# Masked embedding sums on one core: blocks and tail of the loads re-cut, masks by pairs in a ring of two, engines in loops

## The chip, the core and the metric

The kernel runs on one core of a Trainium2 chip. The metric is device time in microseconds (us). The kernel before takes 134.94 us, the median of three runs (134.66 to 135.19).

## The reference

`x0` is 1024 rows of 12500 integers, each 0 or 1; `W` is 12500 x 16, float32.

```python
m = (x0 > 0).astype(W.dtype)
s = m @ W                              # 1024 x 16
q = m @ jnp.sum(W * W, axis=-1)        # 1024
y = 0.5 * (jnp.sum(s * s, axis=-1) - q)
```

## The kernel before

The fields (12500) are the contraction. They are cut into 97 chunks of 128 partitions and 84 fields left over; chunk c holds field p x 97 + c on partition p, so a run of chunks is one contiguous row per partition. A chunk of x is 128 x 1024 int32, 512 KB. The host lays x out transposed; the last 8 chunks (the tail) are laid out apart by groups of batch tiles (a batch tile is 128 of the 1024 rows; `TILE_GROUPS` are tiles 0-3, 4-5, 6 and 7).

SP (the sync engine, from line 94) issues the loads on one queue: the weights, the 84 left rows, and then the 89 main chunks in five blocks of 15 and one of 14, alternating between the two buffers `x_half`. A block's load waits until all masks of the block before it in the same buffer are made (`mask_ready`). Seven tail pieces follow (line 113), and at the end the store of `y`. The last 84 rows of the weights come on ScalarE's queue, after GpSimd has zeroed their place.

VectorE (from line 130) first splits the weights into three bf16 parts, whose sum keeps float32 precision, and appends -0.5 x the row sum of squares as column 17, also in three parts: 3 x 17 = 51 columns per chunk. Then it turns x into bf16 masks, three chunks (3072 columns) at a time (`make_mask`, line 162). From the second block on each mask waits until TensorE has used the group that it overwrites (`mask_used`). After tail pieces 0 and 1, tiles 0-3 are complete: `close` waits for `acc_done`, adds the three parts out of PSUM (line 185), takes half the square (line 191) and sums 17 columns (line 194). Then it masks five more pieces and closes tiles 4-7.

TensorE (from line 205) multiplies, per chunk, eight mask tiles (stationary, 128 x 128) by the chunk's 51 columns, and accumulates each batch tile in a PSUM bank of its own. Five turns of 15 chunks are a loop with register addresses (line 226); the last block and the tail are written out.

Of the kernel before, what the change touches and what calls it, by code (L numbers as in the profile page):

```python
# [25 lines left out]
LAST = MAIN - TURNS * HALF  # L28
# [3 lines left out]
PIECES = [(0, 0, 4), (0, 4, 4), (1, 0, 8), (2, 0, 8), (3, 0, 4), (3, 4, 2), (3, 6, 2)]  # L32


def build(nc: bass.Bass, x: bass.AP, x_left: bass.AP, W: bass.AP, out: bass.AP):

    FIELDS, FACTORS = W.shape
    COLS = FACTORS + 1
    WHOLE = CHUNKS * P
    REST = FIELDS - WHOLE  # L40
    MAIN_GROUPS = TURNS * GROUPS + (LAST + GROUP - 1) // GROUP
    assert 0 < REST < P and 0 < LAST < HALF and GROUPS * GROUP == HALF

    w_rows = W[0:WHOLE, :].rearrange("(p c) f -> p c f", c=CHUNKS)

    with ExitStack() as ctx:
# [10 lines left out]
        w = sb("w", [P, CHUNKS + 1, FACTORS], F32)  # L57
        w_left = sb("w_left", [P, CHUNKS + 1, FACTORS], F32)
        w_sq = sb("w_sq", [P, CHUNKS + 1, FACTORS], F32)
        q = sb("q", [P, CHUNKS + 1], F32)  # L60
        q_half = sb("q_half", [P, CHUNKS + 1], F32)
        q_left = sb("q_left", [P, CHUNKS + 1], F32)
        wq_parts = sb("wq_parts", [P, CHUNKS + 1, PARTS, COLS], BF16)
# [5 lines left out]
        w_zeroed = sem("w_zeroed")  # L69
        w_loaded = sem("w_loaded")  # L70
        w_squared = sem("w_squared")
        rest_loaded = sem("rest_loaded")
        half_loaded = [sem(f"half_loaded{h}") for h in range(2)]
        piece_loaded = [sem(f"piece_loaded{n}") for n in range(len(PIECES))]
        prep_done = sem("prep_done")
        rest_ready = sem("rest_ready")
        mask_ready = sem("mask_ready")
        mask_used = sem("mask_used")
        acc_done = sem("acc_done")
# [4 lines left out]
        CLOSE_STEPS = 6  # L84
# [10 lines left out]
        def _(sp):  # L95
            sp.dma_start(w[:, 0:CHUNKS, :], w_rows).then_inc(w_loaded, 16)  # L96
            sp.dma_start(x_rest[0:REST, :], x_left).then_inc(rest_loaded, 16)  # L97
            for b in range(TURNS):
                if b >= 2:

                    sp.wait_ge(mask_ready, (b - 1) * GROUPS)
                at = b * HALF * BATCH
                sp.dma_start(x_half[b % 2][:, :], x[:, at:at + HALF * BATCH]).then_inc(half_loaded[b % 2], 16)  # L103
            sp.wait_ge(mask_ready, (TURNS - 1) * GROUPS)
            at = TURNS * HALF * BATCH
            sp.dma_start(x_half[TURNS % 2][:, 0:LAST * BATCH],
                         x[:, at:at + LAST * BATCH]).then_inc(half_loaded[TURNS % 2], 16)

            sp.wait_ge(mask_ready, TURNS * GROUPS)
            for n in range(len(PIECES)):  # L110
                a, size = piece_place(n)
                at = MAIN * BATCH + a
                sp.dma_start(x_half[(TURNS + 1) % 2][:, a:a + size], x[:, at:at + size]).then_inc(piece_loaded[n], 16)
# [5 lines left out]
        @block.scalar  # L119
        def _(act):  # L120
            act.wait_ge(w_zeroed, 1)
            act.dma_start(w[0:REST, CHUNKS, :], W[WHOLE:FIELDS, :]).then_inc(w_loaded, 16)

        @block.gpsimd
        def _(pool):
            nc.gpsimd.memset(w[:, CHUNKS, :], 0.0).then_inc(w_zeroed, 1)  # L126
            pool.wait_ge(w_loaded, 32)
            nc.gpsimd.tensor_tensor(w_sq[:, :, :], w[:, :, :], w[:, :, :], ALU.mult).then_inc(w_squared, 1)  # L128

        @block.vector  # L130
        def _(dve):
# [7 lines left out]
            dve.wait_ge(w_loaded, 32)  # L139
            nc.vector.tensor_copy(w_part(0), w[:, :, :]).then_inc(prep_done, 1)  # L140
            dve.wait_ge(prep_done, 1)
            nc.vector.tensor_tensor(w_left[:, :, :], w[:, :, :], w_part(0), ALU.subtract).then_inc(prep_done, 1)  # L142
            dve.wait_ge(prep_done, 2)
            nc.vector.tensor_copy(w_part(1), w_left[:, :, :]).then_inc(prep_done, 1)  # L144
            dve.wait_ge(prep_done, 3)
            nc.vector.tensor_tensor(w_part(2), w_left[:, :, :], w_part(1), ALU.subtract).then_inc(prep_done, 1)  # L146
# [8 lines left out]
            nc.vector.tensor_tensor(q_left[:, :], q_half[:, :], q_part(0), ALU.subtract).then_inc(prep_done, 1)  # L155
            dve.wait_ge(prep_done, 8)
            nc.vector.tensor_copy(q_part(1), q_left[:, :]).then_inc(prep_done, 1)  # L157
            dve.wait_ge(prep_done, 9)
            nc.vector.tensor_tensor(q_part(2), q_left[:, :], q_part(1), ALU.subtract).then_inc(prep_done, 1)  # L159
# [4 lines left out]
            dve.wait_ge(rest_loaded, 16)  # L164
            make_mask(mask_rest[0:REST, :], x_rest[0:REST, :]).then_inc(rest_ready, 1)

            for b in range(TURNS + 1):
                dve.wait_ge(half_loaded[b % 2], (b // 2 + 1) * 16)
                size = (HALF if b < TURNS else LAST) * BATCH
                for g in range(GROUPS):  # L170
                    if b >= 1:

                        dve.wait_ge(mask_used, (b - 1) * GROUPS + g + 1)
# [106 lines left out]
```

## Time and profile before

| | us |
|---|---|
| median of the runs | 134.94 |
| the profiled execution | 134.87 |
| its span | 133.1 |
| VectorE busy | 68.6 |
| TensorE matmuls busy | 39.4 |
| last instruction of VectorE ends | 131.25 |

The profile is that of one execution. Its span runs from the first instruction to the last; 1.8 us of the measured time lie outside it. Idle time of an engine is put down to what released it. PE is TensorE (PEld its weight loads), DVE is VectorE, ACT ScalarE, POOL GpSimd, SP the sync engine; a trailing q (SPq) is an engine's instruction sequencer. Matmuls are pipelined: the busy time of a run of them is from the first start to the last end.

### The profile page before, as it was taken

The page shows a single profiled execution, that of the slowest core. Times are in us where ns is not written, and L with a number is a line of the kernel's source. Part 1 is how long each engine was busy: PE and PEld are TensorE (multiplying, and loading weights), DVE is VectorE, ACT ScalarE, POOL GpSimd, SP SyncE. Part 2 cuts the span into 40 slices and gives each one's busy share as a digit, 9 for nine tenths or more (in the row PEclk, how much of TensorE's full clock was granted, in tenths as well). Part 3 has the DMA queues.
Part 4 walks back from the last instruction along what each step waited for, and adds up shares of the span by engine and source line. Part 5 has one row for each costly group of instructions (what it writes and reads, how often), then busy time and mean ns, then how long its engine had stood idle before and what let it go on. Part 6 is the DMA issues. An engine that isn't in the chain of part 4 may idle for free.

```text
span 133.1 us, 1795 instructions
## 1 busy us (share of the span) xinstructions
PE 39.4 (30%) x784; PEld 35.0 (26%) x784; DVE 68.6 (52%) x54; POOL 3.9 (3%) x6
## 2 busy tenths in 40 slices
PE   0000010077300077200476001772005750057731
PEld 0000010066300066200465001661005640046631
DVE  0299940599000698001993007970029920199893
POOL 0280000000000000000000000000000000000000
PEclk9999999999999999999999999999999999999975
DMA  4989796979797989889796979797979696999100
GB/s 137 503 351 536 314 572 295 572 314 554 332 540 332 536 351 499 388 369 517 314 572 295 572 314 554 332 554 332 521 327 534 293 552 283 416 426 387 47 2 1
DMA packets 2359, 52.05 MB, mean 391 GB/s; under 512 B 480, under 2 KB 736, under 8 KB 1204
## 3 DMA queue, kind: packets, MB, share of 16 engines
q1 hardware_dynamic: 2258, 52.00, 91.6%
q8 instruction: 2, 0.03, 0.1%
q10 hardware_dynamic: 98, 0.01, 0.0%
q14 instruction: 1, 0.01, 0.0%
HBM read 52.00 MB, written 0.00 MB: 391 GB/s over the span
## 4 chain that ended last, share of the span: by engine, by line
DMA 73%; DVE 22%; PE 2%; issue 1%; SPq 1%; DVEq 0%
DMA x_half<-x_dram 73%; DVE masks L162 21%; PE acc L208 2%; DVE sums L185 1%; DVE sums L191 0%; SPq L97 0%; SPq L96 0%; SPq L103 0%; DVE y L194 0%; DVEq L181 0%
## 5 line engine op out<-in xcount | busy, mean ns | idle before, releaser
L162 DVE TENSOR_SCALAR masks<-x_half 128x3072 bf16<-128x3072 int32 (+4 forms) x37 | 54.9, 1553 | 55.5 <-DMA x_half<-x_dram 55.5
L208 PE MATMUL acc<-wq_parts,masks 128*128 (+1 forms) x776 | 38.9, 220 | 72.6 <-DVE masks L162 72.6
L208 PEld LDWEIGHTS acc<-wq_parts,masks 128*128 128x128 bf16 x776 | 34.6, 120 | 76.9 <-issue 62.7
L208 PE MATMUL acc<-wq_parts,mask_rest 84*128 84x51 bf16 x8 | 0.5, 219 | 18.3 <-DVE mask_rest L162 18.3
L208 PEld LDWEIGHTS acc<-wq_parts,mask_rest 84*128 84x128 bf16 x8 | 0.4, 116 | 18.2 <-DVE wq_parts L159 18.2
L142 DVE TENSOR_TENSOR w_left<-w,wq_parts 128x1568 f32<-128x1568 f32 x1 | 4.3, 4266 | 0.0
L140 DVE CAST wq_parts<-w 128x1568 bf16<-128x1568 f32 x1 | 1.0, 980 | 5.7 <-DMA w<-W_dram 5.7
L128 POOL TENSOR_TENSOR w_sq<-w 128x1568 f32<-128x1568 f32 x1 | 3.6, 3588 | 4.9 <-DMA w<-W_dram 4.9
L146 DVE TENSOR_TENSOR wq_parts<-w_left,wq_parts 128x1568 bf16<-128x1568 f32 x1 | 1.8, 1794 | 0.0
L149 DVE TENSOR_REDUCE q<-w_sq 128x98 f32<-128x1568 f32 x1 | 1.8, 1777 | 0.0
L185 DVE TENSOR_REDUCE sums<-acc 128x68 f32<-128x204 f32 x2 | 0.7, 371 | 1.0 <-PE acc L208 1.0
L144 DVE CAST wq_parts<-w_left 128x1568 bf16<-128x1568 f32 x1 | 1.0, 978 | 0.0
L162 DVE TENSOR_SCALAR mask_rest<-x_rest 84x1024 bf16<-84x1024 int32 x1 | 0.8, 848 | 0.0
L159 DVE TENSOR_TENSOR wq_parts<-q_left,wq_parts 128x98 bf16<-128x98 f32 x1 | 0.6, 604 | 0.0
L191 DVE SCALAR_TENSOR_TENSOR sums<-sums 128x64 f32<-128x64 f32 x2 | 0.5, 226 | 0.1
L194 DVE TENSOR_REDUCE y<-sums 128x4 f32<-128x68 f32 x2 | 0.4, 224 | 0.1
L153 DVE CAST wq_parts<-q_half 128x98 bf16<-128x98 f32 x1 | 0.4, 386 | 0.0
L157 DVE CAST wq_parts<-q_left 128x98 bf16<-128x98 f32 x1 | 0.4, 386 | 0.0
L155 DVE TENSOR_TENSOR q_left<-q_half,wq_parts 128x98 f32<-128x98 f32 x1 | 0.4, 358 | 0.0
L151 DVE TENSOR_SCALAR q_half<-q 128x98 f32<-128x98 f32 x1 | 0.2, 211 | 0.0
L126 POOL MEMSET w<- 128x16 f32 x1 | 0.1, 112 | 0.3 <-POOLq L271 0.3
L271 POOL MEMSET const-float32-0.0<- 128x1 f32 x1 | 0.1, 101 | 0.2 <-issue 0.2
(3 smaller groups left out, 0.3 us busy)
## 6 DMA issues: line engine op xcount, KB each, us to landing
x_half<-x_dram SPq DMA_DIRECT2D x5, 7680.0 KB, 27.8
x_half<-x_dram SPq DMA_DIRECT2D x1, 7168.0 KB, 26.6
x_half<-x_dram SPq DMA_DIRECT2D x3, 1024.0 KB, 13.1
w<-W_dram SPq DMA_DIRECT2D x1, 776.0 KB
x_half<-x_dram SPq DMA_DIRECT2D x1, 512.0 KB, 15.8
x_rest<-left_dram SPq DMA_DIRECT2D x1, 336.0 KB
x_half<-x_dram SPq DMA_DIRECT2D x1, 256.0 KB, 16.0
x_half<-x_dram SPq DMA_DIRECT2D x2, 128.0 KB, 15.8
```

Source lines behind the costliest of these rows:

```text
L128: nc.gpsimd.tensor_tensor(w_sq[:, :, :], w[:, :, :], w[:, :, :], ALU.mult).then_inc(w_squared, 1)
L140: nc.vector.tensor_copy(w_part(0), w[:, :, :]).then_inc(prep_done, 1)
L142: nc.vector.tensor_tensor(w_left[:, :, :], w[:, :, :], w_part(0), ALU.subtract).then_inc(prep_done, 1)
L144: nc.vector.tensor_copy(w_part(1), w_left[:, :, :]).then_inc(prep_done, 1)
L146: nc.vector.tensor_tensor(w_part(2), w_left[:, :, :], w_part(1), ALU.subtract).then_inc(prep_done, 1)
L149: nc.vector.tensor_reduce(q[:, :], w_sq[:, :, :], AX_X, ALU.add).then_inc(prep_done, 1)
L153: nc.vector.tensor_copy(q_part(0), q_half[:, :]).then_inc(prep_done, 1)
L159: nc.vector.tensor_tensor(q_part(2), q_left[:, :], q_part(1), ALU.subtract).then_inc(prep_done, 1)
L162: return nc.vector.tensor_scalar(dst, src, 0.0, None, ALU.is_gt)
L185: nc.vector.tensor_reduce(sums[:, j:j + k, :], acc[:, j:j + k, 0:PARTS * COLS].rearrange("p j (t f) -> p j f t", t=PARTS), AX_X, ALU.add). ...
L191: nc.vector.scalar_tensor_tensor(out=half, in0=half, scalar=0.5, in1=half, op0=ALU.mult, op1=ALU.mult).then_inc(close_done, 1)
L208: return nc.tensor.matmul(acc[:, j, 0:PARTS * COLS], mask, weights, start=start, stop=stop, skip_group_check=True)
```

## The change

The left rows are padded from 84 to 96, and laid out over 128 partitions as two shares (64 rows x 2 and 32 rows x 4), inside the same tensor as x; the weights get 99 columns of chunks and come in one load over 128 partitions. The main part is 92 chunks: four blocks of 14 in turn, then blocks of 14, 8, 6, 4 and 4; the tail is 5 chunks in five pieces, by tiles 0-3, 4-5, 6, and tile 7 in 3 and 2 chunks. Masks are made two chunks at a time into a ring of two places; the tail's masks have a buffer of their own. VectorE makes the masks of the first four blocks in a loop of two turns, TensorE multiplies all 46 pairs in a loop of 23 turns. VectorE no longer closes tiles 0-3 between tail pieces: after all masks it adds the parts of seven tiles, then of the eighth, and squares and sums all eight at once.

```diff
@@ shapes and constants @@
-TAIL = 8
-HALF = 15
-GROUP = 3
-GROUPS = HALF // GROUP
-TURNS = MAIN // HALF
-LAST = MAIN - TURNS * HALF
+TAIL = 5
+LEFT_ROWS = (64, 32)
+LEFT = sum(BATCH * rows // P for rows in LEFT_ROWS)
+ALL_CHUNKS = CHUNKS + len(LEFT_ROWS)
+HALF = 14
+TURNS = 2
+BLOCKS = [(0, 0, HALF), (1, 0, 8), (1, 8, 6), (0, 0, 4), (0, 4, 4)]
+TAIL_AT = (0, 8)
+PAIR = 2
+RING = 2
+HALF_PAIRS = HALF // PAIR
+PAIRS = MAIN // PAIR
-PIECES = [(0, 0, 4), (0, 4, 4), (1, 0, 8), (2, 0, 8), (3, 0, 4), (3, 4, 2), (3, 6, 2)]
+PIECES = [(0, 0, 5), (1, 0, 5), (2, 0, 5), (3, 0, 3), (3, 3, 2)]
@@ buffers @@
-        x_rest = sb("x_rest", [P, BATCH], I32)
-        masks = sb("masks", [P, HALF * BATCH], BF16)
-        mask_rest = sb("mask_rest", [P, BATCH], BF16)
+        x_left = sb("x_left", [P, LEFT], I32)
+        masks = sb("masks", [P, RING, PAIR * BATCH], BF16)
+        mask_tail = sb("mask_tail", [P, TAIL * BATCH], BF16)
+        mask_left = sb("mask_left", [P, LEFT], BF16)
@@ sync @@
-            sp.dma_start(w[:, 0:CHUNKS, :], w_rows).then_inc(w_loaded, 16)
-            sp.dma_start(x_rest[0:REST, :], x_left).then_inc(rest_loaded, 16)
-            for b in range(TURNS):
+            def load_block(n):
+                h, c, k = BLOCKS[n]
+                at = block_start(n) * BATCH
+                sp.dma_start(x_half[h][:, c * BATCH:(c + k) * BATCH],
+                             x[:, at:at + k * BATCH]).then_inc(block_loaded[n], 16)
+
+            sp.dma_start(w[:, :, :], W).then_inc(w_loaded, 16)
+            at = CHUNKS * BATCH
+            sp.dma_start(x_left[:, :], x[:, at:at + LEFT]).then_inc(left_loaded, 16)
+            for b in range(2 * TURNS):
                 if b >= 2:
-                    sp.wait_ge(mask_ready, (b - 1) * GROUPS)
+                    sp.wait_ge(mask_ready, (b - 1) * HALF_PAIRS)
...
+            sp.wait_ge(mask_ready, (2 * TURNS - 1) * HALF_PAIRS)
+            load_block(0)
+            sp.wait_ge(mask_ready, 2 * TURNS * HALF_PAIRS)
+            load_block(1)
+            load_block(2)
+
+            sp.wait_ge(mask_ready, (2 * TURNS + 1) * HALF_PAIRS)
+            load_block(3)
+            load_block(4)
+            h, c = TAIL_AT
             for n in range(len(PIECES)):
...
@@ scalar and gpsimd: the weights' last rows are no longer loaded and zeroed apart @@
-            act.wait_ge(w_zeroed, 1)
-            act.dma_start(w[0:REST, CHUNKS, :], W[WHOLE:FIELDS, :]).then_inc(w_loaded, 16)
-            nc.gpsimd.memset(w[:, CHUNKS, :], 0.0).then_inc(w_zeroed, 1)
@@ vector @@
+            def pair_mask(slot, h, c):
+                src = x_half[h][:, c * BATCH:(c + PAIR) * BATCH]
+                make_mask(masks[:, slot, :], src).then_inc(mask_ready, 1)
+
+            dve.wait_ge(left_loaded, 16)
+            make_mask(mask_left[:, :], x_left[:, :]).then_inc(left_ready, 1)
+
+            with dve.Fori(0, TURNS, 1) as turn:
+                for h in range(2):
+                    dve.wait_ge(half_loaded[h], (turn + 1) * 16)
+                    for n in range(HALF_PAIRS):
+                        k = h * HALF_PAIRS + n
+
+                        dve.wait_ge(mask_used, turn * (2 * HALF_PAIRS) + (k + 1))
+                        pair_mask(k % RING, h, n * PAIR)
+
+            for b, (h, c, count) in enumerate(BLOCKS):
+                dve.wait_ge(block_loaded[b], 16)
+                for n in range(count // PAIR):
+                    k = block_start(b) // PAIR + n
+                    dve.wait_ge(mask_used, k + 1)
+                    pair_mask(k % RING, h, c + n * PAIR)
...
+            for n in range(len(PIECES)):
                 dve.wait_ge(piece_loaded[n], 16)
+                tail_mask(n).then_inc(tail_ready, 1)
...
             dve.wait_ge(acc_done, 1)
-            close(0, 4, 0)
-            for n in range(2, len(PIECES)):
-                tail_mask(n)
+            add_parts(0, TILES - 1).then_inc(close_done, 1)
             dve.wait_ge(acc_done, 2)
-            close(4, 4, 3)
+            add_parts(TILES - 1, 1).then_inc(close_done, 1)
+            dve.wait_ge(close_done, 2)
+            half = sums[:, :, 0:FACTORS]
+            nc.vector.scalar_tensor_tensor(out=half, in0=half, scalar=0.5, in1=half, op0=ALU.mult,
+                                           op1=ALU.mult).then_inc(close_done, 1)
+            dve.wait_ge(close_done, 3)
+            nc.vector.tensor_reduce(y[:, :], sums[:, :, :], AX_X, ALU.add).then_inc(close_done, 1)
@@ tensor @@
+            for n, rows in enumerate(LEFT_ROWS):
+                share = BATCH * rows // P
                 for j in range(TILES):
...
+                    g, a = j * P // share, at + j * P % share
+                    last = product(j, mask_left[g * rows:(g + 1) * rows, a:a + P],
+                                   wq_parts[g * rows:(g + 1) * rows, CHUNKS + n, :, :].rearrange("p t f -> p (t f)"),
+                                   start=n == 0)
+                last.then_inc(mask_used, 1)
+                at += share
+
+            with pe.Fori(0, PAIRS // RING, 1) as turn:
+                for s in range(RING):
+                    pe.wait_ge(mask_ready, turn * RING + (s + 1))
+                    for c in range(PAIR):
+                        weights = weights_of(turn * (RING * PAIR) + (s * PAIR + c))
+                        for j in range(TILES):
+                            a = c * BATCH + j * P
+                            last = product(j, masks[:, s, a:a + P], weights)
                     last.then_inc(mask_used, 1)
...
+            for n in range(len(PIECES)):
                 last = tail_products(n)
-            last.then_inc(acc_done, 1)
+                if n == 2 or n == len(PIECES) - 1:
+
+                    last.then_inc(acc_done, 1)
```

The host side pads and lays out x and W to match. The float32 scratch buffers `w_left` and `q_left` are renamed `w_rest` and `q_rest`.

## Rows read from the trace of the kernel before

**Rows 1.** The page: busy per engine, and DMA busy in 40 slices.

```profile
PE 39.4 (30%) x784; PEld 35.0 (26%) x784; DVE 68.6 (52%) x54; POOL 3.9 (3%) x6
...
DMA  4989796979797989889796979797979696999100
```

**Rows 2.** The chain that ended last: start us, us, what.

```profile
89.17 26.60 DMA x_half<-x_dram
...
115.79 3.10 DVE masks L162 x2
...
120.81 5.17 DVE masks L162 x4
...
127.45 1.23 DVE masks L162
...
131.03 0.22 DVE y L194
```

**Rows 3.** Timeline, masks of four blocks and a load's issue: start us, us, what, [idle before].

```profile
24.83 8.44 DVE L162 TENSOR_SCALAR masks<-x_half 128x3072 bf16<-128x3072 int32 x5 [6.70 <-DMA x_half<-x_dram]
...
33.29 0.33 SPq L103 DMA_DIRECT2D x_half<-x_dram  x1
...
44.41 8.43 DVE L162 TENSOR_SCALAR masks<-x_half 128x3072 bf16<-128x3072 int32 x5 [11.14 <-DMA x_half<-x_dram]
...
62.56 8.44 DVE L162 TENSOR_SCALAR masks<-x_half 128x3072 bf16<-128x3072 int32 x5 [9.72 <-DMA x_half<-x_dram]
...
115.79 10.17 DVE L162 TENSOR_SCALAR masks<-x_half 128x3072 bf16<-128x3072 int32 x7 [8.51 <-DMA x_half<-x_dram]
```

**Rows 4.** DMA queues in 37.9:39, 39:123.7, 123.7:126: packets, MB, share of 16 engines.

```profile
q8 instruction: 1, 0.02, 5.5%
...
q1 hardware_dynamic: 1577, 36.07, 99.2%
...
q8 instruction: 1, 0.02, 3.0%
```

**Rows 5.** Windows: length, PE, PEld, DVE, POOL busy, PEclk, DMA share, GB/s.

```profile
114.00:122.00 8.00, 3.49 (x72) 3.22 (x72) 6.21 (x4) 0.00 (x0) 1.00 0.99 412
...
123.50:124.00 0.50, 0.50 (x14) 0.45 (x12) 0.50 (x2) 0.00 (x0) 1.00 0.31 94
...
125.00:125.40 0.40, 0.40 (x16) 0.35 (x14) 0.40 (x1) 0.00 (x0) 1.00 0.06 20
```

**Rows 6.** Groups by form, VectorE: busy us, mean ns of one, idle before.

```profile
L162 DVE TENSOR_SCALAR masks<-x_half 128x3072 bf16<-128x3072 int32 x29 | 48.9, 1755 | 55.5 <-DMA x_half<-x_dram 55.5
...
L162 DVE TENSOR_SCALAR masks<-x_half 128x2048 bf16<-128x2048 int32 x4 | 4.7, 1220 | 0.0
...
L185 DVE TENSOR_REDUCE sums<-acc 128x68 f32<-128x204 f32 x2 | 0.7, 371 | 1.0 <-PE acc L208 1.0
...
L191 DVE SCALAR_TENSOR_TENSOR sums<-sums 128x64 f32<-128x64 f32 x2 | 0.5, 226 | 0.1
L194 DVE TENSOR_REDUCE y<-sums 128x4 f32<-128x68 f32 x2 | 0.4, 224 | 0.1
```

**Rows 7.** Timeline of TensorE's groups and a close; then two windows as in rows 5.

```profile
46.32 1.22 PE L208 MATMUL acc<-wq_parts,masks 128*128 x24 [11.68 <-DVE masks L162]
...
47.98 1.22 PE L208 MATMUL acc<-wq_parts,masks 128*128 x24 [0.45 <-DVE masks L162]
...
126.02 0.58 PE L208 MATMUL acc<-wq_parts,masks 128*128 128x51 bf16 x16 [0.56 <-DVE masks L162]
...
126.64 0.37 DVE L185 TENSOR_REDUCE sums<-acc 128x68 f32<-128x204 f32 x1 [0.67 <-PE acc L208]
...
128.72 1.61 PE L208 MATMUL acc<-wq_parts,masks 128*128 128x51 bf16 x32 [2.12 <-DVE masks L162]
...
44.40:60.00 15.60, 6.10 (x120) 5.43 (x120) 8.43 (x5) 0.00 (x0) 1.00 0.97 421
...
128.00:130.00 2.00, 1.28 (x30) 1.29 (x30) 2.00 (x5) 0.00 (x0) 0.50 0.01 4
```

More of the change, by code:

```diff
@@ L83, in build, with block_start @@
         PREP_STEPS = 10
-        CLOSE_STEPS = 6
+        CLOSE_STEPS = 4
+        def block_start(n):
+            return 2 * TURNS * HALF + sum(k for _, _, k in BLOCKS[:n])
         def piece_place(n):
@@ L161, in make_mask @@
             def make_mask(dst, src):
                 return nc.vector.tensor_scalar(dst, src, 0.0, None, ALU.is_gt)
[L164 to L173, printed above, removed]
-                    a, e = g * GROUP * BATCH, min((g + 1) * GROUP * BATCH, size)
-                    make_mask(masks[:, a:e], x_half[b % 2][:, a:e]).then_inc(mask_ready, 1)
+            def pair_mask(slot, h, c):
+                src = x_half[h][:, c * BATCH:(c + PAIR) * BATCH]
+                make_mask(masks[:, slot, :], src).then_inc(mask_ready, 1)
@@ L179, in tail_mask, with add_parts @@
+            for n in range(len(PIECES)):
                 dve.wait_ge(piece_loaded[n], 16)
[L181 to L185 removed]
+                tail_mask(n).then_inc(tail_ready, 1)
+            def add_parts(j, k):
+                return nc.vector.tensor_reduce(
@@ L212, in weights_of @@
                 return wq_parts[:, bass.ds(chunk, 1), :, :].rearrange("p c t f -> p (c t f)")
-            def chunk_products(n, chunk):
-                for j in range(TILES):
-                    a = n * BATCH + j * P
-                    last = product(j, masks[:, a:a + P], weights_of(chunk))
-                return last
-            pe.wait_ge(prep_done, PREP_STEPS)
-            pe.wait_ge(rest_ready, 1)
-            for j in range(TILES):
-                product(j, mask_rest[0:REST, j * P:(j + 1) * P],
-                        wq_parts[0:REST, CHUNKS, :, :].rearrange("p t f -> p (t f)"), start=True)
@@ L226, in _ @@
-            with pe.Fori(0, TURNS, 1) as turn:
-                for g in range(GROUPS):
-                    pe.wait_ge(mask_ready, turn * GROUPS + (g + 1))
-                    for c in range(GROUP):
-                        last = chunk_products(g * GROUP + c, turn * HALF + (g * GROUP + c))
-                    last.then_inc(mask_used, 1)
-            for g in range(GROUPS):
-                pe.wait_ge(mask_ready, TURNS * GROUPS + g + 1)
-                for n in range(g * GROUP, min((g + 1) * GROUP, LAST)):
-                    last = chunk_products(n, TURNS * HALF + n)
-                last.then_inc(mask_used, 1)
+            pe.wait_ge(prep_done, PREP_STEPS)
@@ L242, in tail_products @@
                 a, _ = piece_place(n)
[L243 removed]
+                pe.wait_ge(tail_ready, n + 1)
                 for c in range(k):
@@ L246, in tail_products @@
                         at = a + (c * tiles + t) * P
-                        last = product(j + t, masks[:, at:at + P], weights_of(MAIN + first + c),
+                        last = product(j + t, mask_tail[:, at:at + P], weights_of(MAIN + first + c),
                                        stop=first + c == TAIL - 1)
                 return last
-            tail_products(0)
-            tail_products(1).then_inc(acc_done, 1)
-            for n in range(2, len(PIECES)):
+            for n in range(len(PIECES)):
                 last = tail_products(n)
-            last.then_inc(acc_done, 1)
+                if n == 2 or n == len(PIECES) - 1:
+                    last.then_inc(acc_done, 1)
 def kernel(r_x0, L0_rec_W):
@@ L262 @@
     xT = np.asarray(r_x0).T
-    W = np.ascontiguousarray(np.asarray(L0_rec_W))
-    rows = xT[0:CHUNKS * P].reshape(P, CHUNKS, BATCH)
+    W = np.asarray(L0_rec_W)
+    fields, factors = W.shape
+    whole = CHUNKS * P
+    rows = xT[0:whole].reshape(P, CHUNKS, BATCH)
     laid = [rows[:, 0:MAIN, :].reshape(P, MAIN * BATCH)]
```

97 lines of the change are left out of this document (45 added, 52 removed).

## The prediction

> **What bounds the kernel now.** I read the page first: VectorE is busy for 52% of the span, TensorE for 30%, and the DMA line shows nines almost everywhere until the last three slices [rows 1]. The chain of waits says the same in order of time [rows 2]: the loads, then VectorE from 115.79 to 125.98 us, then a strict alternation of VectorE and TensorE until 131.25. So two things set the end: when the stream of loads ends, and how much VectorE still has to do by then.
>
> The stream first. Blocks of 15 chunks reach VectorE at 24.83, 44.41, 62.56 and so on, the last block, of 14, at 115.79 [rows 3]. From 44.41 to 62.56 is 18.15 us, from 44.41 to 115.79 71.38 us for 59 chunks: 1.21 us per chunk in both, whatever VectorE does (512 KB in 1.21 us is 433 GB/s). A block's masks end 8.5 us after it lands, when the next load is issued (33.29, [rows 3]), so the queue always holds half a block or more. One interval is not 18.15 but 19.58, 1.43 too long. In it lies a packet that is no load's: one of 0.02 MB on an instruction queue between 37.9 and 39 us, 5.5% of 16 engines for 1.1 us, that is 0.97 us of one DMA engine [rows 4]; the other 0.46 I put down to its turn among the loads' packets. A block counts as landed when its slowest engine is done, and no later spacing is short: that engine stays behind. The end of the stream confirms it [rows 5]: until 122 the queue moves 412 GB/s, in 123.5 to 124 94, and in 125.0 to 125.4 still 20, about one engine's sixteenth (433/16 = 27). Fifteen engines are done by 124.0; one works until about 125.4. A second fetch at 123.7 to 126 [rows 4] falls where nothing waits for its engine.
>
> VectorE next. After 115.79 it has 22 chunks of masks before it: 14 of the last block, 8 of the tail. It makes a 3072-column mask every 1.667 us (TensorE's groups start at 46.32 and 47.98, [rows 7]; each mask's record is 1755 ns, so neighbours overlap by 88 ns); a 2048-column one takes 1220 ns, hence 1.13 apart [rows 6]. It is therefore busy until 125.98, after the stream. Then come a wait for TensorE and a first close (126.64 to 127.43), five masks from 127.45, a second wait and close (to 131.25).
>
> **The change, part by part.**
>
> *Blocks.* Let L(c) be when chunk c can be masked: 24.83 + 1.21 x (c - 15) [rows 3]. The new weights (792 KB for 781) and left rows (384 for 336) add 59 KB ahead of the first block, 0.14 us for all of L; I drop it inside the half microsecond allowed below. Blocks end at c = 14, 28, 42, 56, 70, 78, 84, 88 and 92, the pieces at 94.5, 95.75, 96.375, 96.75 and 97. L(70) is 91.4, L(78) 101.1, L(84) 108.3, L(88) 113.2, L(92) 118.0, L(94.5) 121.0, L(95.75) 122.5, L(96.375) 123.3, L(96.75) 123.7. For the last piece the formula gives 124.1, rows 5 say 124.0 for fifteen engines, and a lag up to 0.5 lies between a last byte and its mask; more and shorter rows cost a little too. I take 124.3 (124.0 to 124.5), and 123.9 for the piece before. No queue runs dry: the last seven loads (4, 4 and five pieces) are issued when the 70th chunk is masked, at about 91.4 + 8 = 99.4, and the queue then holds chunks until 108.3. VectorE clears every block before the next lands: four pairs take 4.6 us of 7.2, two pairs 2.35 of 4.8. So at 118.0 it has four chunks to do, not fourteen.
>
> *Instruction fetches.* Before, TensorE's program holds 16 + 240 + 224 + 128 = 608 matmuls and weight loads (left rows, loop body, last block, tail). After it is 32 + 64 + 80 = 176. I expect the fetch at 37.9 to go, and with it the 1.43 us. If it stays, everything from L(28) on is 1.43 later.
>
> *Masks by pairs, a ring of two.* 46 masks of 1.13 replace 29 of 1.667 and one of 1.13: 52.1 us for 92 chunks against 49.5 for 89, 2.6 more VectorE time beside a stream that leaves half of VectorE idle. The new wait: mask k+2 needs the products of pair k. From its start that is 1.22 (mask) + 0.15 (46.32 less the mask's end at 44.41 + 1.755) + 15 x 0.0434 + 0.222 (16 products: the pitch is (1.22 - 0.222)/23) + 0.04 (126.02 + 0.58 to 126.64), 2.28 us against 2 x 1.13 [rows 6, 7]. It costs 0.02 us per two masks, nothing at the end, where each block has its cover. Queued behind a mask that waits are only the next masks and, by their counts, SP's loads; SP has 8 us of cover.
>
> *Loops.* The wait counts and addresses in registers cost nothing visible now: 24 products in the loop take 1.22 us and start 0.15 after their mask. TensorE's back-edge is new in number: 22 instead of 4. The old ones lie in waits of 10 us, so the trace bounds one only between 0 and 10. Per pair TensorE has 1.13 - 0.69 = 0.44 us to spare, and a block of seven pairs may take 16.9 - 1.5. I take 0, by the nearest rows, those of waits and addresses inside the loop. VectorE has two turns.
>
> *TensorE's price.* 16 products take 0.58 us at 126.02 and 32 take 1.61 at 128.72, where the granted clock is 0.50, that is 1.2 GHz [rows 7]; those at 46.32 take as long per product, though their granted clock reads 1.00. I reckon all with 0.0434, the slow pitch.
>
> *Start.* One weight load instead of two, 99 columns instead of 98, 16 short products instead of 8: all of it was over by 24.83 - 6.70 = 18.1 us [rows 3], and L(14) = 23.6 hides it. The price if that cover went would be under 0.3.
>
> *The end.* Masks go by 0.522 ns per column ((1755 - 1220)/1024): 1.49, 0.82, 0.49, 0.35, 0.29 us for the five pieces. 121.0 to 122.5; 122.5 to 123.35; 123.35 to 123.85; 123.9 to 124.25; 124.3 to 124.59. Products of piece 0 run 122.65 to 123.7, of piece 1 to 124.15, of piece 2 to 124.4, so seven tiles are ready before the last mask is. The sum over three parts of seven tiles: 204 elements take 371 ns and 68 elements 224 [rows 6], 1.08 ns per element more, so 357 take 536 (bounds 371, no growth, and 650, in proportion). It ends at 125.13. The last two products end at 124.59 + 0.15 + 0.04 + 0.22, 125.0, under it. Then the eighth tile (51 elements, 0.21), the square (twice 64 wide, 0.226 + 0.07), the last sum (136 elements, 0.30), 0.03 before each: 126.03.
>
> **Sum.** 131.25 - 126.03 = 5.2 us. The output's store and what follows are as before, so the span goes from 133.1 to 127.9 and the profiled time from 134.87 to 129.65 (1.8 us lie around the span); the median of the runs is 134.94. Forecast: 129.7. Of the 5.2, about 1.4 is the late engine, the rest VectorE's backlog and the close in the middle.
>
> **The rivals.**
> 1. *The fetch stays,* by TensorE or another engine, before the last blocks. For it: I read no owner from the trace. Against: less than a third of the code. 129.65 + 1.43 = 131.1. Chance 0.17.
> 2. *The back-edges fetch.* Each of 22 jumps back may refetch its code from memory. A fetch that falls into the stream puts 1.43 us on one engine: with n of them the time is 129.65 + 1.43n, slower than before from the fourth on, and 161 with 22; each also stalls TensorE by 0.97 or more. For it: nothing shows a short loop. Against: the old loop jumps back four times, and the stretch from 39 to 123.7 us, which holds three of them, has the loads' queue alone [rows 4]. The Trainium skill, Runtime: NRT & Kernel Launch, section Instruction fetch mechanics, says that a taken branch whose target is outside the loaded pages forces a fetch and advises unrolling for it; by that rule this body, small enough for such a window, is safe unless it is laid across it badly, and the trace's single fetch agrees so far. Chance 0.05.
> 3. *The stream ends no earlier for pieces.* Rows of 1 to 10 KB at the end move slower than estimated, or the closes grow in proportion: 0.5 + 0.2 + 0.4 us more, 130.7. For it: 412 GB/s in 114 to 122, which takes in the old tail's pieces, against 433 in the blocks [rows 3, 5]. Chance 0.13.
>
> **How the numbers follow.** Forecast 0.65, rivals 0.17, 0.05 and 0.13. The range is 128.9 (landing at 124.0, no growth of the sum until the last product holds it, 0.4 less; and 0.35 for the first loads, now even over the partitions, whose price no row shows) to 131.5 (rival 1 with a good third of rival 3). Differences under 0.5% (0.7 us) can't be told from none; the forecast and rivals 1 and 3 are all 2.5% or more faster. Faster 0.93, same 0.02, slower 0.05.
>
> **What would show it.** No instruction packet between 20 and 124 us; second block 16.95 after the first; L(92) at 118.0; the last block's masks done before the first piece lands; all sixteen engines done within a microsecond; seven-tile sum near 0.54 us; y finished at 126.0. Wrong if VectorE still waits for TensorE between masks by more than 0.1 us, or if a block's spacing differs from 1.21 us per chunk.

## The result, and the profile after

The changed kernel takes 130.44 us (median of four runs, 130.06 to 130.96) where the kernel before takes 134.83: a ratio of 0.9673, 95% interval 0.9634 to 0.9713. The forecast was 129.7, its range 128.9 to 131.5. The profiled execution took 130.06 us with a span of 128.3; all rows of this section are of it. Three more measurements of the changed kernel, on two chips, gave medians of 131.27, 130.65 and 131.22, beside 134.88, 135.04 and 135.12 for the kernel before: the gain lies between 3.6 and 4.4 us.

The page after, busy time and the DMA line in 40 slices, and the queues; it answers [rows 1]:

```profile
PE 42.9 (33%) x792; PEld 36.2 (28%) x792; DVE 70.0 (55%) x66; POOL 3.0 (2%) x5
...
DMA  4989999999999998989797979696999999999950
...
q1 hardware_dynamic: 2448, 52.07, 95.2%
q14 instruction: 1, 0.01, 0.0%
```

VectorE is busy 1.4 us longer than before, and the kernel is shorter. The nines now reach up to the last two slices. The 16 KB packets of queue q8 [rows 4] are gone; one of 8 KB on another instruction queue, q14, is left.

VectorE's timeline after (start us, us, what, idle before and what ended it); it answers [rows 3]:

```profile
23.45 8.09 DVE L183 TENSOR_SCALAR masks<-x_half 128x2048 bf16<-128x2048 int32 x7 [5.74 <-DMA x_half<-x_dram]
40.39 8.09 DVE L183 TENSOR_SCALAR masks<-x_half 128x2048 bf16<-128x2048 int32 x7 [8.85 <-DMA x_half<-x_dram]
57.35 8.09 DVE L183 TENSOR_SCALAR masks<-x_half 128x2048 bf16<-128x2048 int32 x7 [8.87 <-DMA x_half<-x_dram]
...
108.16 3.52 DVE L183 TENSOR_SCALAR masks<-x_half 128x2048 bf16<-128x2048 int32 x3 [2.66 <-DMA x_half<-x_dram]
113.05 2.36 DVE L183 TENSOR_SCALAR masks<-x_half 128x2048 bf16<-128x2048 int32 x2 [1.38 <-DMA x_half<-x_dram]
118.63 2.36 DVE L183 TENSOR_SCALAR masks<-x_half 128x2048 bf16<-128x2048 int32 x2 [3.21 <-DMA x_half<-x_dram]
121.72 3.48 DVE L183 TENSOR_SCALAR mask_tail<-x_half 128x2560 bf16<-128x2560 int32 x5 [0.73 <-DMA x_half<-x_dram]
125.12 0.66 DVE L218 TENSOR_REDUCE sums<-acc 128x119 f32<-128x357 f32 x2
125.82 0.29 DVE L229 SCALAR_TENSOR_TENSOR sums<-sums 128x128 f32<-128x128 f32 x1
126.14 0.29 DVE L232 TENSOR_REDUCE y<-sums 128x8 f32<-128x136 f32 x1
```

From 23.45 to 40.39 is 16.94 us for 14 chunks, 1.21 per chunk: no interval is stretched as the first of before was. VectorE waits for a load ahead of every block, the last included. (Here and below, where a chunk is said to land, the time is the start of the mask that waited for it.) Only in one place is a landing off the line: from 113.05 to 118.63 is 5.58 us for four chunks, where 4.84 were due. y is finished at 126.43, 4.82 us before the 131.25 of [rows 2].

DMA queues in the window 115 to 116 us, and the windows at the end (length, PE, PEld, DVE, POOL busy, PEclk, DMA share, GB/s), which answer [rows 4, 5]:

```profile
q1 hardware_dynamic: 26, 0.43, 104.1%
q14 instruction: 1, 0.01, 2.0%
...
123.50:124.00 0.50, 0.50 (x16) 0.50 (x14) 0.50 (x1) 0.00 (x0) 1.00 0.17 60
124.00:124.50 0.50, 0.50 (x16) 0.49 (x14) 0.50 (x2) 0.00 (x0) 1.00 0.06 19
```

The q14 packet lies in the stretched interval, 2.0% of 16 engines for 1 us, that is 0.32 us of one engine. In 124 to 124.5 us 19 GB/s still move, no more than one engine's share (433/16 = 27): a late engine again, now behind a different packet. The trace records sixteen landings for each load, as many as there are DMA engines, and they show it directly. In the kernel before, the sixteenth comes 1.34 to 1.43 us after the fifteenth for every load of x from the second block on. In the changed kernel's execution here it comes 0.2 us or less after it up to chunk 88, and 0.63 to 0.67 after it from chunk 92 on, behind the packet. The last piece's fifteenth landing is at 124.25 and its sixteenth at 124.89; its mask starts at 124.91, so VectorE waits for that one engine to the end.

### The profile page after: what moved, and what is told of

Same layout as the page of the kernel before. It is cut to its first block, busy times and chain, and to the rows that moved or that the text cites. A ratio compares the mean times of both kernels' runs of the same rounds, so it can differ in the third digit from the quotient of the medians.

```text
span 128.3 us, 1924 instructions
## 1 busy us (share of the span) xinstructions
PE 42.9 (33%) x792; PEld 36.2 (28%) x792; DVE 70.0 (55%) x66; POOL 3.0 (2%) x5
## 4 chain that ended last, share of the span: by engine, by line
DMA 75%; DVE 16%; PE 3%; issue 3%; SPq 2%; DVEq 0%
DMA x_half<-x_dram 75%; DVE masks L183 14%; PE acc L237 3%; DVE mask_tail L183 1%; SPq L112 1%; DVE sums L218 0%; SPq L139 0%; SPq L117 0%; SPq L115 0%; DVE sums L229 0%; DVE y L232 0%; DVEq L198 0%
## 5 line engine op out<-in xcount | busy, mean ns | idle before, releaser
L183 DVE TENSOR_SCALAR masks<-x_half 128x2048 bf16<-128x2048 int32 x46 | 53.3, 1224 | 50.0 <-DMA x_half<-x_dram 50.0
L237 PE MATMUL acc<-wq_parts,masks 128*128 x736 | 40.1, 222 | 63.5 <-DVE masks L183 63.5
L161 DVE CAST wq_parts<-w 128x1584 bf16<-128x1584 f32 x1 | 1.8, 1802 | 5.3 <-DMA w<-W_dram 5.3
L183 DVE TENSOR_SCALAR mask_tail<-x_half 128x2560 bf16<-128x2560 int32 (+4 forms) x5 | 3.4, 693 | 0.8 <-DMA x_half<-x_dram 0.7
L149 POOL TENSOR_TENSOR w_sq<-w 128x1584 f32<-128x1584 f32 x1 | 2.8, 2826 | 4.9 <-DMA w<-W_dram 4.9
L163 DVE TENSOR_TENSOR w_rest<-w,wq_parts 128x1584 f32<-128x1584 f32 x1 | 2.7, 2699 | 0.0
L237 PE MATMUL acc<-wq_parts,mask_tail 128*128 128x51 bf16 x40 | 2.3, 222 | 1.3 <-DVE mask_tail L183 1.3
L237 PEld LDWEIGHTS acc<-wq_parts,mask_tail 128*128 128x128 bf16 x40 | 2.0, 119 | 1.6 <-DVE mask_tail L183 1.4
L167 DVE TENSOR_TENSOR wq_parts<-w_rest,wq_parts 128x1584 bf16<-128x1584 f32 x1 | 1.8, 1807 | 0.0
L165 DVE CAST wq_parts<-w_rest 128x1584 bf16<-128x1584 f32 x1 | 1.8, 1806 | 0.0
```

What stands on the lines that cost most here:

```text
L163: nc.vector.tensor_tensor(w_rest[:, :, :], w[:, :, :], w_part(0), ALU.subtract).then_inc(prep_done, 1)
L165: nc.vector.tensor_copy(w_part(1), w_rest[:, :, :]).then_inc(prep_done, 1)
L167: nc.vector.tensor_tensor(w_part(2), w_rest[:, :, :], w_part(1), ALU.subtract).then_inc(prep_done, 1)
L183: return nc.vector.tensor_scalar(dst, src, 0.0, None, ALU.is_gt)
L237: return nc.tensor.matmul(acc[:, j, 0:PARTS * COLS], mask, weights, start=start, stop=stop, skip_group_check=True)
```

## The experiments

**The changed kernel again, three times.**

> The changed kernel once more, as the measure for its neighbours. Both theories: 130.4 us (the runs so far gave 130.06 to 130.96), one 8 KB instruction packet near 115 us, y finished near 126.4.

> The changed kernel a third time, as the measure for its neighbours: 130.3 to 131.4 us, one 8 KB instruction packet near 115 us, landing of chunk 92 near 118.8, y finished 126.4 to 126.9.

> The changed kernel a fourth time, as the measure for its neighbours: 130.3 to 131.4 us, the 8 KB packet near 115.8 us, y finished 126.4 to 126.9.

Medians 131.27 (130.27 to 131.45), 130.65 (129.79 to 131.38) and 131.22 (130.09 to 131.78). In the profiled executions chunk 92 landed at 119.13, 118.78 and 118.82, and y ended at 126.92, 126.59 and 126.62. A part of this spread lies outside the span. The changed kernel's four profiled executions took 1.8 us more than their spans (130.06 for 128.3; 130.22 for 128.4) or 2.5 and 2.4 (131.3 for 128.8; 130.93 for 128.5). With the larger difference, and only then, the profile has one more packet after the span; here the first repeat in 128 to 133 us:

```profile
q8 instruction: 1, 0.02, 1.2%
```

The queue q8 is TensorE's, as an experiment below shows; so it seems that the end of TensorE's program is itself sometimes fetched late. The times of all runs show how often. In nine of the changed kernel's 20 runs the time is 1.8 us longer than the span, in eleven 2.3 to 3.0; in the 39 runs of the kernel before that were made beside the repeats and experiments it is always 1.7 to 1.8. So the change has brought a cost of 0.5 to 1.2 us in about half of its runs that the rows within the span don't show, and the gain by the spans is larger than that by the times: the median spans of the three repeats are 128.8, 128.45 and 128.6 beside 133.1, 133.3 and 133.35, that is 4.3 to 4.9 us. What decides when this happens was not tried. Where kernels are compared below, their spans say more than their times.

**How much of VectorE's backlog the small blocks take away.**

```diff
-BLOCKS = [(0, 0, HALF), (1, 0, 8), (1, 8, 6), (0, 0, 4), (0, 4, 4)]
-TAIL_AT = (0, 8)
+BLOCKS = [(0, 0, 8), (1, 0, HALF), (0, 0, HALF)]
+TAIL_AT = (1, 0)
...
```

> The changed kernel with the last five blocks as 8, 14, 14 (the block that lands last has 14 chunks), all else as is. Theory A (VectorE's backlog behind the last block is a term of the time): the block lands near 118.6, seven masks take 8.1 and the five pieces 3.1, so y ends near 131.0 and the time is 130.4 + 4.6 = 135.0. Rival (the end is set by when the stream ends, at 125, and the backlog is mostly under it): under 132.

Measured 136.6 us (136.34 to 137.59), 5.3 more than the changed kernel beside it and even slower than the kernel before (ratio 1.0146, 1.0099 to 1.0193). Its VectorE timeline:

```profile
84.03 4.65 DVE L181 TENSOR_SCALAR masks<-x_half 128x2048 bf16<-128x2048 int32 x4 [1.52 <-DMA x_half<-x_dram]
102.40 8.09 DVE L181 TENSOR_SCALAR masks<-x_half 128x2048 bf16<-128x2048 int32 x7 [13.72 <-DMA x_half<-x_dram]
120.15 8.09 DVE L181 TENSOR_SCALAR masks<-x_half 128x2048 bf16<-128x2048 int32 x7 [9.66 <-DMA x_half<-x_dram]
128.16 3.10 DVE L181 TENSOR_SCALAR mask_tail<-x_half 128x2560 bf16<-128x2560 int32 x5
```

The pieces are masked without a wait, from 128.16. y ends at 132.74, 5.82 after the neighbour's 126.92. Of this 1.0 is a later landing: chunk 92 is masked from 120.15 where the neighbour has 119.13. The main cause is an effect that I had not reckoned with, worth 1.4: from 84.03 to 102.40 is 18.37 us for 14 chunks instead of 16.95. Their load is issued at 82.54, when the block of 8 ahead of it is nearly through, and all sixteen landings of the load are late alike, the first 1.03 us before the last as in the blocks around it: no single engine is late, the queue ran short. (Against it stand a first mask 0.25 earlier than the neighbour's and an 8 KB packet that costs 0.8 here and 1.0 there.) From chunk 92 to y it is 12.59 us here and 7.79 in the neighbour: the other 4.8 answer to the 4.6 expected. The backlog is a term of the time; that the stream's end alone sets it is refuted.

**TensorE's program made long again.** The last 7 of its 23 loop turns are written out in a first kernel, all 23 in a second:

```diff
-            with pe.Fori(0, PAIRS // RING, 1) as turn:
+            def turn_products(turn):
...
+            with pe.Fori(0, PAIRS // RING - 7, 1) as turn:
+                turn_products(turn)
+            for turn in range(PAIRS // RING - 7, PAIRS // RING):
+                turn_products(turn)
```

> The changed kernel with the last 7 of TensorE's 23 loop turns written out, which gives its program about the length of the kernel before. Theory A (a second page of TensorE's program is fetched through one of the DMA engines of the loads, and puts it behind for good): one or two 16 KB instruction packets, one in the stream, landings behind it 1.0 to 1.4 us late, time 131.4 to 131.9. Rival (the late engine of before came from its uneven first loads): 130.4, landings as in the changed kernel.

> The changed kernel with all 23 turns of TensorE written out: some 1500 instructions, five or six pages of 16 KB. If the fetches all go through one DMA engine, each adds up to 1.4 us: 130.4 + 7 = 137.5. If they are spread over engines, only the latest counts: 131.5 to 132. If fetches cost the stream nothing: 130.4.

Measured 130.58 (130.21 to 130.84) and 130.74 us (130.54 to 130.84), beside 131.27; the median spans are 128.75 and 128.95, beside 128.8. The packets came as foreseen, two and six of them on q8 (the page's queues of the kernel with all 23 turns written out, then its windows):

```profile
q8 instruction: 6, 0.10, 0.3%
...
124.00:124.50 0.50, 0.50 (x14) 0.50 (x15) 0.50 (x1) 0.00 (x0) 1.00 0.39 141
```

So TensorE owns q8, and its program's length decides how many packets there are. But they cost little here. With 7 turns written out a packet falls at 102.5 us; chunk 84 then lands at 109.15 and chunk 88 at 114.04, 0.76 later than the neighbour's 108.39 and 113.28, though this execution's first mask began 0.29 earlier (23.40 for 23.69): the packet made it 1.05 late. Yet chunk 92 lands at 118.94 against 119.13, since by there the 8 KB packet has made the neighbour's stream as late. In this kernel two of its sixteen landings stand out, 0.86 and 1.06 us after the other fourteen: the two packets fell on two engines. With all 23 written out, five 16 KB packets and the 8 KB one lie before 118 us. Chunk 92 comes 96.03 us after the first mask, where the neighbour's takes 95.44 and 78 chunks at 1.21 would take 94.38; so they make it 1.65 late together, not five times 1.05 or more. At 124 to 124.5 us this kernel still moves 141 GB/s, five engines' share, where the changed kernel moves 19: the fetches are spread over engines, and the latest engine counts. My expectation for the first kernel (131.4 to 131.9) was wrong. Of the three for the second, that of fetches without a cost (130.4) is the nearest in time, but the landings and the end of the stream are those of spread fetches, at a smaller price than I had put on them. y ends 103.40 and 103.82 us after the first mask, beside 103.23.

**The fuller partitions of the first loads.** The 84 left rows in a load of 84 partitions, and the weights' last rows on ScalarE's queue, as before:

```diff
-            sp.dma_start(w[:, :, :], W).then_inc(w_loaded, 16)
-            sp.dma_start(x_left[:, :], x[:, at:at + LEFT]).then_inc(left_loaded, 16)
+            sp.dma_start(w[:, 0:CHUNKS, :], w_rows).then_inc(w_loaded, 16)
+            sp.dma_start(x_left[0:REST, :], x_84).then_inc(left_loaded, 16)
...
+            act.dma_start(w[0:REST, CHUNKS, :], W[WHOLE:FIELDS, :]).then_inc(w_loaded, 16)
...
```

> The changed kernel with the 84 left rows and the weights' last 84 rows loaded as before: 84 partitions in a load of their own, the weights' part on ScalarE's queue. Theory A (the fuller spread is worth nothing, since each DMA engine that takes part carries 24 KB both ways): chunk 14 lands 0 to 0.2 us later than 23.5, time 0 to 0.3 more than the changed kernel. Rival (uneven first loads leave engines behind for good): landings 0.9 us later throughout, time +0.9.

130.2 us (129.99 to 130.28) beside 130.65; the median spans are 128.35 and 128.45. Chunk 14 is masked from 23.84 instead of 23.68, y ends at 126.33 instead of 126.59. This part of the change is worth nothing that can be measured, as expected; no engine stays 0.9 behind for it.

**The close in the middle.** The changed kernel with two closes:

```diff
+            masked(0)
+            masked(1)
             dve.wait_ge(acc_done, 1)
+            close(0, 4, 0)
+            for n in range(2, len(PIECES)):
+                masked(n)
+            dve.wait_ge(acc_done, 2)
+            close(4, 4, 3)
...
-                if n == 2 or n == len(PIECES) - 1:
+                if n == 0 or n == len(PIECES) - 1:
```

> The changed kernel with the closing as before: tiles 0 to 3 closed between tail masks 1 and 2, tiles 4 to 7 at the end. Theory A (VectorE is what ends last, so a close among the masks delays those behind it): close from 124.4 to 125.3, last mask ends 126.4, y 127.7, that is 1.25 us more than the changed kernel. Rival (the first close fits in the time between two pieces): no more than 0.3 us.

131.17 us (130.89 to 131.52) beside 130.65 (129.79 to 131.38). The medians are 0.5 apart, the median spans 0.9 (129.35 and 128.45): three of the neighbour's six runs have the longer time outside the span, and none of these four. In the profiled executions y ends at 127.50 and 126.59, 0.9 apart, where I had expected 1.25:

```profile
124.49 0.37 DVE L215 TENSOR_REDUCE sums<-acc 128x68 f32<-128x204 f32 x1 [0.23 <-PE acc L245]
124.90 0.23 DVE L224 SCALAR_TENSOR_TENSOR sums<-sums 128x64 f32<-128x64 f32 x1
125.16 0.22 DVE L227 TENSOR_REDUCE y<-sums 128x4 f32<-128x68 f32 x1
125.30 0.95 DVE L183 TENSOR_SCALAR mask_tail<-x_half 128x640 bf16<-128x640 int32 x3
```

The close holds VectorE from 124.49 to 125.30, and the last three masks stand behind it; one close at the end is the better order.

**Whose the 8 KB packet is, and what it costs.** First VectorE's program nine instructions shorter:

```diff
+                    with dve.Fori(0, HALF_PAIRS // 2, 1) as step:
+                        for m in range(2):
...
-            nc.vector.tensor_scalar(q_half[:, :], q[:, :], -0.5, None, ALU.mult).then_inc(prep_done, 1)
+            nc.gpsimd.tensor_scalar(q_half[:, :], q[:, :], -0.5, None, ALU.mult).then_inc(prep_done, 1)
...
```

> The changed kernel with VectorE's program nine instructions shorter ahead of the tail: the five small steps on q go to GpSimd, and six of seven pairs of a block are an inner loop of three turns. Theory A (the 8 KB packet at 115 us belongs to VectorE, comes when it gets to about its 64th instruction, and puts one DMA engine 0.7 us behind): the packet comes after 122 us, chunk 92 lands at 118.1, y ends 0.5 to 0.7 us earlier, 0.5 us less than the changed kernel beside it. Rival (it belongs to another engine, or costs nothing): packet at the same place, or the same time without it.

130.64 us (130.48 to 131.12), as the 130.65 beside it: no gain, nor in the median spans (128.7 and 128.45). But the packet moved, from 116 us to the window 119.5 to 119.9. Chunk 92 lands at 118.17, where a stream without it is due, and the wait comes one load later:

```profile
118.17 2.36 DVE L186 TENSOR_SCALAR masks<-x_half 128x2048 bf16<-128x2048 int32 x2 [2.53 <-DMA x_half<-x_dram]
122.15 3.48 DVE L186 TENSOR_SCALAR mask_tail<-x_half 128x2560 bf16<-128x2560 int32 x5 [1.62 <-DMA x_half<-x_dram]
```

The owner is VectorE: its program was shortened ahead of that point, and the packet went with the place in it. (GpSimd's program was changed too, but made longer, which would not delay a packet of its own.) The time did not move: from 118.17 to 122.15 is 3.98 us for 2.5 chunks where 3.03 were due, so the packet costs 0.95 in its new place, and none of the loads behind it makes that good. My expectation that it would come after 122 us was wrong. So the next kernel took it out of the stream:

```diff
-TURNS = 2
-BLOCKS = [(0, 0, HALF), (1, 0, 8), (1, 8, 6), (0, 0, 4), (0, 4, 4)]
+TURNS = 3
+BLOCKS = [(0, 0, 4), (0, 4, 4)]
...
```

> The changed kernel with blocks of 14, 14, 14, 14, 14, 14, 4, 4: VectorE's loop has three turns of 14 pairs and its program is 17 instructions shorter; the block of 14 that ends at chunk 84 (8 and 6 before) leaves VectorE at work without a break from 108.3 to 121. Theory A (VectorE's second page of code is fetched through one engine of the loads and keeps it late): no instruction packet before the end of the stream, chunk 92 lands at 118.1, y ends near 125.9 and the time is 0.5 to 0.7 us under the changed kernel beside it. Rival 1: the backlog of the block of 14 costs more than that, last mask later than 125.3, time equal or more. Rival 2 (some engine always ends late): the stream ends as in the changed kernel without the packet.

129.59 us (129.28 to 129.75), beside 131.22 (130.09 to 131.78) for the changed kernel; against the kernel before 0.9584 (0.9554 to 0.9614), where the changed kernel beside it had 0.9695 (0.9646 to 0.9744). The span is 127.5 against 128.5. It is the fastest of all that ran. Timeline of VectorE, then the queues from 20 to 124 us, then two windows:

```profile
108.08 12.81 DVE L177 TENSOR_SCALAR masks<-x_half 128x2048 bf16<-128x2048 int32 x11 [8.94 <-DMA x_half<-x_dram]
120.87 3.53 DVE L177 TENSOR_SCALAR mask_tail<-x_half 128x2560 bf16<-128x2560 int32 x5
124.31 0.66 DVE L212 TENSOR_REDUCE sums<-acc 128x119 f32<-128x357 f32 x2
...
q1 hardware_dynamic: 1755, 44.15, 98.7%
...
123.00:123.50 0.50, 0.50 (x15) 0.48 (x13) 0.49 (x2) 0.00 (x0) 1.00 0.43 147
123.50:124.00 0.50, 0.50 (x14) 0.47 (x13) 0.50 (x2) 0.00 (x0) 1.00 0.01 4
```

No instruction packet lies in the stream, and the stream ends with all engines together: 4 GB/s in 123.5 to 124, against 60 and then 19 in the changed kernel. y ends at 125.62, 1.0 before the neighbour's 126.62, where 0.5 to 0.7 were expected. Of this 1.0, 0.48 are there from the first mask on (23.27 for 23.75), which differs by as much between executions with the same first loads; the median spans, of five and of six runs, are 0.9 apart (127.7 and 128.6). Up to chunk 84, ahead of the packet, the two kernels keep step: 84.81 and 84.70 us from the first mask. The block of 14 in place of 8 and 6 keeps VectorE at work from 108.08 to 120.89 without a break and costs nothing, since the first tail piece lands only then, at 120.84. Its sixteenth landing is 0.16 us after the fifteenth, and that of the last piece 0.17. Both rivals fall. The further 0.7 between the medians lies outside the span: four of the neighbour's six runs have the longer time there, and none of these five. A packet on q14 comes at 128.6 us, after the span.

**TensorE's fetch taken from the kernel before.** First by a loop inside the loop, with the mask address in a register:

```diff
+                        mask = masks[:, bass.ds(g * (GROUP * BATCH) + (c * BATCH + j * P), P)]
+                        last = product(j, mask, weights)
...
+            with pe.Fori(0, TURNS, 1) as turn:
+                with pe.Fori(0, GROUPS, 1) as g:
+                    group(turn, g, GROUP)
...
```

> The kernel before with TensorE's program shortened alone: its loop over five groups of three chunks is a loop inside the loop over turns, the last block's four full groups a loop too; loads, masks and closes as they were. Theory A (the fetch at 37.9 us made all landings after it 1.4 late, and VectorE's backlog hangs on the last block's landing): no 16 KB packet in the stream, second block 18.2 after the first, last block at 114.4, time 134.9 - 1.4 = 133.5. Rival (another engine is nearly as late, or the fetch was not the cause): 134.5 to 135.0.

155.72 us (155.29 to 155.99), 20.6 more than the kernel before beside it (135.12): nothing that I had expected. The chain shows TensorE (start us, us, what):

```profile
101.56 1.15 PE acc L208 x8
102.73 1.10 PE acc L208 x8
103.86 1.10 PE acc L208 x8
```

Groups of eight products start 1.17 and 1.13 us apart, 144 ns for each product, where those of [rows 7] take 43. The address of the mask, the stationary operand, had become a register's; the weights' address was one before too, at no cost that could be seen. But the two differ in one thing more: the weights' address changes once for eight products, the mask's with every product. The trace has 754 register instructions on TensorE (`FUSED_REGOPS`) here against 80 before, and inside a group one of them, of 46 ns, stands ahead of each product's load of the mask, with 124 ns from one product to the next. Whether the register in that operand or the instruction that sets it anew for each product is what costs, no run separates. TensorE became the bound. About the stream the run still tells what was asked: blocks are masked from 25.26 and 43.42, 18.16 apart where 19.58 had been, and from 20 to 126 us the loads' queue is alone. Then the same with constant addresses:

```diff
+            with pe.Fori(0, MAIN_GROUPS // RING - 1, 1) as turn:
+                for s in range(RING):
+                    pe.wait_ge(mask_ready, turn * RING + (s + 1))
+                    group_products(s, turn * (RING * GROUP) + s * GROUP, GROUP)
...
```

> The kernel before with TensorE's program short and all of its mask addresses constant: two groups of three chunks as a ring, 14 loop turns of both, the last two groups and the tail written out; the tail's masks have a buffer of their own. Loads, mask sizes, blocks and both closes as before. Theory A (the fetch made every later landing 1.4 late and VectorE's backlog hangs on the last block): no 16 KB packet before 120 us, second block 18.2 after the first, last block masked from 114.4, y 1.4 earlier, time 133.5. Rival (some other engine is as late by then, or the ring holds VectorE up): 134.5 or more.

134.15 us (133.96 to 134.61) beside 134.90 (134.68 to 135.32), a ratio of 0.9951 (0.9932 to 0.9971): 0.75 us, half of the 1.4 expected; the rival's 134.5 or more did not come either. The timeline:

```profile
43.11 8.44 DVE L164 TENSOR_SCALAR masks<-x_half 128x3072 bf16<-128x3072 int32 x5 [9.71 <-DMA x_half<-x_dram]
...
114.50 7.90 DVE L164 TENSOR_SCALAR masks<-x_half 128x3072 bf16<-128x3072 int32 x5 [8.52 <-DMA x_half<-x_dram]
...
124.73 0.88 PE L208 MATMUL acc<-wq_parts,mask_tail 128*128 128x51 bf16 x16 [0.26 <-DVE mask_tail L164]
...
125.64 0.37 DVE L185 TENSOR_REDUCE sums<-acc 128x68 f32<-128x204 f32 x1 [0.97 <-PE acc L208]
...
130.04 0.23 DVE L194 TENSOR_REDUCE y<-sums 128x4 f32<-128x68 f32 x1
```

The last block lands at 114.50 instead of 115.79, so 1.3 of the 1.43 is gained. y ends at 130.27, only 1.0 earlier. The 0.3 between is at the first close: VectorE waits 0.97 us for TensorE, not 0.67, because 16 products take 0.88 us and not the 0.58 of [rows 7]. The rest, 1.0 in y against 0.75 in the medians, lies outside the span: the median spans are 0.95 apart (132.15 and 133.1), and the time is 2.0 us longer than the span in all six runs, where the kernel before has 1.8.

## Why the prediction was right

The mechanism of the main part held: the end was VectorE's backlog behind a late block, and the small blocks at the end turn most of it into a wait for loads. The forecast missed by 0.7 us (129.7 for 130.44), and the profiled execution by 0.4 (129.65 for 130.06); the repeats' 131.27, 130.65 and 131.22 are 1.0 to 1.6 above it, two of them near the upper end of the range. One step was wrong, the absence of fetches, and in part it was luck that the time came out near the forecast: rival 1, a fetch by another engine before the last blocks, is what the trace shows in kind, and its 131.1 lies as near to 130.44 as the forecast does. It cost less than the 1.43 that I had put on it. By its steps:

- *Spacing and landings.* 16.94 and 16.96 us for 14 chunks where 16.95 were forecast; chunk 14 at 23.45 for 23.6, chunk 84 at 108.16 for 108.3, chunk 88 at 113.05 for 113.2. Right.
- *No instruction packet between 20 and 124 us.* This step was wrong. TensorE's packets went, as I said, but one of VectorE's, which had lain after the stream, came into it. Chunk 92 landed at 118.63 for 118.0, and the last piece's mask began at 124.92 (the masks end at 125.21, the last takes 0.29) for 124.3, outside the 124.0 to 124.5 I had allowed. In the kernel of three turns, without the packet, y ends at 125.62, below my 126.03; counted from the first mask it is 102.35 us, for 102.43 forecast.
- *The fetch's 1.4 us in the old kernel.* Right as a lateness, 18.15 for 19.58, and too large as a saving: alone it is worth 0.75 us in the times, 0.95 in the spans. A lateness of one engine is not added to a path; it counts until the next late engine or another wait takes its place.
- *Masks by pairs, the ring.* Seven masks take 8.09 us, 1.144 apart, where 1.14 were forecast (2.28 for two). Right.
- *Loops.* The back-edges cost nothing visible: products start 0.14 us after their mask with the loop's jump between every two pairs. Rival 2 is out. By the rule of the Trainium skill cited there, a body within the loaded pages is safe, and 22 jumps without one packet agree with it.
- *The end.* The seven-tile sum took 522 ns for 536, the eighth 210 for 210, the square 292, the last sum 294. Both sums together took 0.66 us. From the last mask's start to y were 1.51 us where I had 1.73, which hid a third of the late landing.
- *Pieces and sums, rival 3.* From the landing of chunk 92 to that of the last piece are 6.29 us, where the forecast had 6.3; the 0.5 more of this rival did not come, and the sum did not grow in proportion. Rival 3 is out.
- *Outside the span.* I took 1.8 us, as before. It is 2.3 to 3.0 in eleven of 20 runs, a cost of the change that I had not seen; that, and not the rows of the span, makes most of the difference between the repeats' 131.2 and the 130.4 of the first measurement.
- *The middle close.* I did not price it by itself; it is worth 0.9 us in the trace and in the spans.
- *The first loads over 128 partitions.* Named without a price; no measurable worth.

Of the 4.82 us by which y ends earlier, about 1.0 go with TensorE's fetch and 0.9 with the middle close, each measured with the other parts in different states. The other 2.9 are the backlog, less what VectorE's fetch gives back. That it isn't an exact sum is shown by the block of 14 at the end: it alone costs 4.8.

## What to carry to other kernels

Where a stream of loads is the bound, ask what the consumer still has to do when the last load lands, and cut the last blocks until it waits for each of them; but keep a load's worth in the queue, or part of the gain is lost (14 chunks took 1.4 us longer in one of the experiments). A transfer is as late as its latest DMA engine, so look at the small packets beside the stream, and find at what point of its program each engine fetches more of it: a shorter program was worth 0.5 to 0.9 us here, and moving a fetch only to another place of the stream nothing. Look at the time outside the span as well, which a change of a program's length can move too. In a loop, an address in a register that changes once for eight products cost nothing visible, one that changes for every product cost 20 us: lay a ring out so that the addresses of what is loaded into TensorE stay constant.

## What the runs showed of the hardware that I had not expected

- With a register in the mask's address, set anew for every product, a product takes 144 ns instead of 43; with one in the weights' address, set once for eight products, nothing visible is added. The operand and the number of register instructions changed together.
- Instruction fetches travel on the same DMA engines as the loads, each on one of them. A 16 KB packet makes its engine 1.05 us late (seven turns written out) to 1.43 (the kernel before), an 8 KB packet 0.25 (113.41 to 118.50 for four chunks, with the 84 rows loaded apart) to 1.0 (113.28 to 119.13 in the first repeat), and it stays late to the end of the stream. What it costs the kernel depends on the engine that it falls on: with the 84 rows loaded apart the packet is there, but the last landing stays 0.2 us behind the others. Several fall on different engines and hardly add up: five of 16 KB with one of 8 KB made chunk 92 1.65 us late.
- At the end of the old kernel 16 products that follow each other closely took 0.58 us, in the stream of the changed kernel 0.87, both with a granted clock that reads 1.00. In the old kernel's stream 24 took 1.22 us, again at 1.00, and at its end 32 took 1.61 at 0.50, which is 1.2 GHz [rows 7]. With the 0.22 us of a single product set off, that is 24 ns from one product to the next for the fast ones and 43 to 45 for all the others. So the pace in the stream is that of the stretch at 0.50, and the 1.00 read there does not fit it; go by the products. At the slower pace the first close of the kernel with TensorE's fetch taken out waits 0.3 us longer.
- The preparation's casts take 1802 ns in the changed kernel and 980 before, for 1584 columns and 1568, while its subtraction takes 2.70 us and 4.27 before. The changed kernel with the 84 rows loaded as before has 98 chunks of weights again, and its cast takes 981 ns. All of this is hidden, 23.4 us being the first landing. The Trainium skill, VectorE: DVE Perf Modes, section Mode 2×_2P, says that the fast mode of such a copy needs the outermost dimension even, or odd and equal on both sides; the destination is 98 chunks wide before and 99 after, with a source that I take as one long row, and the trace agrees.

```profile
L161 DVE CAST wq_parts<-w 128x1584 bf16<-128x1584 f32 x1 | 1.8, 1802 | 5.3 <-DMA w<-W_dram 5.3
```
